# A multi-head graph attention stage: the running sum is scaled in place and added to by VectorE instead of TensorE and ScalarE

## What was changed

Before, VectorE wrote the rescaled sum to a buffer of its own (`kept_sums`), TensorE added it to the messages' product in PSUM with an identity matmul, and ScalarE copied the result back to the accumulator. After, VectorE rescales the accumulator in place, one step later than before, and at the end of the same step adds the product from PSUM to it. The product has two PSUM banks in turn; an unused bank is given up for the second.

```diff
-            kept_sums = sb(g, ph, "kept_sums", [P, 2, H * HW])
...
-        ps_p = pb(g, ph, f"ps_p_{kind}", [P, 512])
+        ps_p = [pb(g, ph, f"ps_p_{kind}{k}", [P, 512]) for k in range(2)]
...
@@ VectorE, first in the step
-                m5, f5 = n - 5, (u - 5) % 4
-                if has(m5, ITEMS):
-                    a5 = g.acc[:, ds(items.tile(m5), 1), 0:acc_w]
-                if multi and has(m5, ITEMS):
-
-                    E["factor"].wait(dve, m5)
-                    E["summed"].wait(dve, m5 - 1)
-                    a5h = a5.rearrange("p t (h c) -> p (t h) c", h=H)
-                    V.tensor_tensor(out=kept_sums[:, (u - 5) % 2].rearrange("p (h c) -> p h c", h=H), in0=a5h,
-                                    in1=factor[:, f5].unsqueeze(2).to_broadcast([P, H, HW]),
+                m6, f6 = n - 6, (u - 6) % 4
+                if has(m6, ITEMS):
+                    sums = g.acc[:, ds(items.tile(m6), 1), 0:acc_w]
+                if has(m6, ITEMS):
+
+                    E["factor"].wait(dve, m6)
+                    E["summed"].wait(dve, m6 - 1)
+                    by_head = sums.rearrange("p t (h c) -> p (t h) c", h=H)
+                    V.tensor_tensor(out=by_head, in0=by_head, in1=factor[:, f6].unsqueeze(2).to_broadcast([P, H, HW]),
                                     op=ALU.mult).then_inc(E["scaled"].sem, 1)
...
@@ VectorE, last in the step
+                if has(m6, ITEMS):
+                    E["partial"].wait(dve, m6)
+                    E["scaled"].wait(dve, m6)
+                    flat = sums.rearrange("p t c -> p (t c)")
+                    V.tensor_tensor(out=flat, in0=flat, in1=ps_p[m6 % 2][:, 0:acc_w], op=ALU.add)\
+                     .then_inc(E["summed"].sem, 1)
-            rolled(dve, ITEMS, U, 5, step)
+            rolled(dve, ITEMS, U, 6, step)
...
@@ TensorE
-                    E["summed"].wait(pe, m5 - 1)
+                    E["summed"].wait(pe, m5 - 2)
...
-                        T_.matmul(ps_p[:, 0:acc_w], lhs, rhs, start=(j == 0), stop=False)
-                    E["scaled"].wait(pe, m5)
-                    T_.matmul(ps_p[:, 0:acc_w], g.ident[:], kept_sums[:, p5], start=False, stop=True)\
-                      .then_inc(E["partial"].sem, 1)
+                        i = T_.matmul(ps_p[m5 % 2][:, 0:acc_w], lhs, rhs, start=(j == 0), stop=(j == J - 1))
+                    i.then_inc(E["partial"].sem, 1)
...
@@ ScalarE
-                if has(m5, ITEMS):
-                    E["partial"].wait(act, m5)
-                    S_.activation(g.acc[:, ds(items.tile(m5), 1), 0:acc_w].rearrange("p t c -> p (t c)"),
-                                  ps_p[:, 0:acc_w], ACT.Copy).then_inc(E["summed"].sem, 1)
```

More of the change, by code:

```diff
@@ L713, in edge_stage @@
         ps_q = pb(g, ph, f"ps_q_{kind}", [P, J, D])
-        ps_e = pb(g, ph, f"ps_e_{kind}", [P, 512])
         ps_a = pb(g, ph, f"ps_a_{kind}", [P, 512])
@@ L722, in edge_stage @@
         edge_max = ps_x[:, 0:J * H].rearrange("p (j h) -> p j h", j=J)
-        tail_q = ps_e[:, 0:J * TAIL].rearrange("p (j c) -> p j c", j=J)
         block = ph.enter_context(nc.Block())
```

## The computation

```python
e = (edge_attr @ We).reshape(E, heads, C)
key_e = k[src] + e
alpha = jnp.sum(q[dst] * key_e, axis=-1) / jnp.sqrt(C)
m = jax.ops.segment_max(alpha, dst, num_segments=N)
p = jnp.exp(alpha - m[dst])
denom = jax.ops.segment_sum(p, dst, num_segments=N)
w = p / (denom[dst] + 1e-16)
msg = (v[src] + e) * w[..., None]
agg = jax.ops.segment_sum(msg.reshape(E, heads * C), dst, num_segments=N)
```

## Where the time went without the edit

| | before |
|---|---|
| median of 3 runs | 7114.02 us (7105.61 to 7114.77) |
| profiled execution, its own time | 7102.89 us |
| its span | 7101.1 us |
| TensorE matmul, busy | 5824.0 us (82%) |
| VectorE, busy | 4501.7 us (63%) |
| ScalarE, busy | 3476.0 us (49%) |
| GpSimd, busy | 4776.4 us (67%) |

### Profiler output for the unedited kernel

One profiled execution on the slowest core, in us unless ns is written; L12 is line 12 of the kernel. 1 busy time (PEld: TensorE's weight loads), 2 busy tenths in 40 slices (PEclk: granted clock), 3 DMA queues, 4 the chain that ended last, 5 costly groups with the idle time before them and its releaser, 6 DMA issues. The chain is left out here.

```text
span 7101.1 us, 177491 instructions
## 1 busy us (share of the span) xinstructions
PE 5824.0 (82%) x40779; PEld 4553.3 (64%) x40779; DVE 4501.7 (63%) x12423; ACT 3476.0 (49%) x8557; POOL 4776.4 (67%) x4738
## 2 busy tenths in 40 slices
PE   3788888899866577777777878887889999999997
PEld 2677777778764366666677777774555555666666
DVE  4344445555567677788889999995444455555554
ACT  2334444445444455556666666663334444444442
POOL 0677777777773277777777777753777777777760
PEclk7778888898887778888888888888999999999999
DMA  2455556666543566666767777655445555555552
GB/s 79 126 143 145 149 151 157 159 164 168 137 92 90 175 186 190 189 191 195 197 198 201 203 204 202 197 166 149 108 109 112 115 117 119 123 123 122 122 117 63
DMA packets 1085570, 1056.98 MB, mean 149 GB/s; under 512 B 398825, under 2 KB 857245, under 8 KB 1084533
## 3 DMA queue, kind: packets, MB, share of 16 engines
q1 hardware_dynamic: 909364, 633.73, 33.1%
q0 software_dynamic: 175168, 411.90, 23.8%
HBM read 885.97 MB, written 159.07 MB: 147 GB/s over the span
## 5 line engine op out<-in xcount | busy, mean ns | idle before, releaser
L752 POOL DMA_INDIRECT ring_multi<-kv_rows,src_cols x1564 | 1777.6, 1137 | 596.4 <-issue 478.7
L1134 POOL DMA_INDIRECT ring_pool<-pool_rows,src_cols x1564 | 1478.4, 945 | 649.6 <-issue 474.4
L1134 POOL DMA_INDIRECT ring_single<-h_rows,src_cols x1564 | 1479.1, 946 | 563.1 <-issue 465.5
L1297 ACT ACTIVATE row_single<-ring_single 128x512 f32 x488 | 308.3, 632 | 1151.3 <-POOLq L1125 668.0
L1297 ACT ACTIVATE row_pool<-ring_pool 128x520 f32 x488 | 309.3, 634 | 1120.8 <-POOLq L1125 1110.4
L837 DVE TENSOR_TENSOR kv<-ring_multi,term_multi 128x1024 f32<-128x1024 f32 x488 | 598.3, 1226 | 322.5 <-POOLq L743 215.6
L924 PE MATMUL ps_p_multi<-message_multi,onehot 128*128 128x136 f32 x3904 | 697.0, 335 | 1.1 <-issue 1.1
L1214 DVE CUSTOM_DVE_ANT_0 masked_single<-mask_single,ps_s_single,start_single 128x512 f32<-128x512 bf16 x488 | 365.0, 748 | 502.8 <-PE ps_s_single L1245 453.9
L924 PEld LDWEIGHTS ps_p_multi<-message_multi,onehot 128*128 128x128 f32 x3904 | 648.0, 243 | 1.4 <-issue 1.4
L1263 PE MATMUL ps_p_pool<-row_pool,probT_pool 128*128 128x129 f32 x3904 | 625.4, 313 | 0.9 <-DVE probT_pool L1227 0.7
L1270 PE MATMUL ps_t_pool<-ident,prob_pool 128*128 128x128 f32 x1952 | 359.6, 315 | 308.5 <-ACT prob_pool L1311 308.1
(11 more groups left out here) (224 smaller groups left out, 12333.2 us busy)
## 6 DMA issues: line engine op xcount, KB each, us to landing
term_multi<-edge_terms SPq DMA_DIRECT2D x488, 256.0 KB
edge_terms<-edge_term SPq DMA_DIRECT2D x391, 256.0 KB
dst_pool<-in_dst_rows SPq DMA_DIRECT2D x488, 128.0 KB
dst_multi<-in_dst_rows SPq DMA_DIRECT2D x488, 128.0 KB
dst_single<-in_dst_rows SPq DMA_DIRECT2D x488, 128.0 KB
query_multi<-query_parts SPq DMA_DIRECT2D x488, 96.0 KB
cols<-query_cols SPq DMA_DIRECT2D x488, 64.0 KB
ring_pool<-pool_rows,src_cols POOLq DMA_INDIRECT x1564
```

The lines of the kernel that those rows point to most:

```text
L752: pool.indirect_dma_start(out=ring[:, u, j, :], out_offset=None, in_=rows, in_offset=bass.IndirectOffsetOnAxis(ap=g.src_cols[:, c:c + 1], ...
L1134: pool.indirect_dma_start(out=ring[:, u, j, :], out_offset=None, in_=rows, in_offset=bass.IndirectOffsetOnAxis(ap=g.src_cols[:, c:c + 1], ...
L1297: S_.activation(row[:, (u + ahead) % U, :, 0:copied], in_ring(items, u, -ahead, 0, copied), ACT.Copy)\
```

## A guess before measuring

The prediction took gathers to bound the multi-head stage early and VectorE from about 4000 us. Losses of 56, 15 and 10 us made 81 us, taking 7114 us to 7195 us, range 7155 to 7235 us.

## On the chip

Run time went up by 1.4%.

The median went from 7109.54 us (6 runs of the kernel before) to 7206.62 us (7197.23 to 7218.54, 6 runs): a ratio of 1.0136, 95% interval 1.0123 to 1.0149. The change costs 97 us.

The account below looks back on a forecast made before the run.

Parts of the forecast that it names:

- VectorE is the limit late in the stage, the gathers early: Multi-head stage: early it waits for the gathers, 5.25 us a step; from about 4000 us VectorE limits, 4.47 us a step.
- Removing the identity product and the ScalarE copy brings nothing: Each step loses one TensorE product and one ScalarE copy; neither engine releases VectorE late in the stage, so no gain.
- The prediction's rival: TensorE/ScalarE turn-around holds VectorE; removing product and copy shortens late steps by 0.2 us, giving 7078 us; faster by over 0.2%: 0.05.
- The add costs 0.31 us a step: Late multi-head steps: the new VectorE add's full 0.29 us plus a little for the semaphore, 4.47 us becoming 4.78 us.
- Address arithmetic behind a short operation: After the short add at the step's end, address arithmetic no longer hidden by the 0.69 us reduction could add some; unsized.
- Early on the gathers hide the add, and a busier VectorE may slow them: Before 3600 us gathers hide the add, apart from an estimated 10 us; gathers slowed by busier VectorE could add some, unsized.
- 56 us after 4000 us: From 4000 us to the multi-head stage's end, about 180 steps pay 0.31 us each.
- 15 us from 3600 to 4000 us: Multi-head stage, 3600 to 4000 us: 43 steps pay 0.14 us each and 44 pay 0.21 us.
- 10 us for the rest: Estimate for bunches of multi-head steps without a new block and the last steps, where gathers do not hide the add.

## Review

### Why the prediction was right in its sum and where two of its steps were off

The main cause of the measured 97 us is the new VectorE add and the wait that it puts in front of the next rescale: without the add the kernel took 7101.19 us, 0.9993 of the time before, and with it a step that VectorE bounds takes 4.94 us instead of 4.47 us. The time of 7207 us lies near the predicted 7195 us in part by luck, as two errors cancelled.

**VectorE is the limit late in the stage, the gathers early: right for the kernel before.** From 4200 to 4400 us the twelve instructions took 4.94 us a step, the eleven 4.47 us, and no wait of VectorE there is on TensorE. From 2800 to 3200 us VectorE waited 70.4 us for gathered blocks in the kernel before; in the kernel after only 4.0 us, so there VectorE set the pace from 2800 us on.

**Removing the identity product and the ScalarE copy brings nothing: right.** With both loads put back beside the new add the kernel took 7202.17 us, 1.0138 of the time before, against 1.0136 without them. The prediction's rival, that VectorE's turn-around with TensorE and ScalarE holds the late step, is settled too: with the product, the copy and the new add all absent a late step took 4.45 us against 4.47 us.

**The add costs 0.31 us a step: too small.** This is the step that failed. The prediction counted the add's 0.29 us and 0.02 us for the semaphore. The runs show 0.47 to 0.48 us a step. The next rescale starts 0.50 us after the add: 0.29 us of the add and 0.21 us idle, in which the signal arrives, the sequencer computes the rescale's address (its row stands at 4405.1 us, the add's end at 4405.02 us), and the instruction starts. Address arithmetic behind a short operation had been named as a possible addition; it is not that by itself. An independent operation of the same size in the same place, for which nothing waits, cost 0.21 us a step (4.68 us) and made the kernel 1.0090 of the time before; the sequencer then computed the rescale's address ahead of that operation, 0.7 us before the rescale started. The wait is needed to expose it. With the add moved ahead of the 0.69 us reduction the idle time was gone, and a late step took 4.62 us.

The Trainium skill, "VectorE: DVE Perf Modes", section "The DRAIN you can't avoid", found that in a chain of eight copies on VectorE a semaphore after each costs nothing extra. The Trainium skill, same page, section "Rules for kernel authors", advises for chained operations to minimize their count and not the semaphores. The first does not carry over to these short operations: with a wait between two operations of 0.29 us they start 0.50 us apart, without one 0.21 us, and the measurement decides. The count matters too, as the 0.21 us a step of the independent operation shows.

**Early on the gathers hide the add, and a busier VectorE may slow them: wrong in its sign.** For the independent operation the first half held: from 2600 to 3400 us that kernel did 154.4 steps against 155.2 before, with gathers of 1.13 us. But the kernel after did 158.8 steps there, and from 2600 to 3600 us a gather took 1.02 us instead of 1.12 us on average. This gave 3.7 steps, 18 us, back. The timelines show where it comes from. First the kernel before, then the kernel after:

```profile
3004.03 1.23 DVE L837 TENSOR_TENSOR kv<-ring_multi,term_multi 128x1024 f32<-128x1024 f32 x1 [0.31 <-issue]
3004.50 1.57 POOL L752 DMA_INDIRECT ring_multi<-kv_rows,src_cols  x1 [0.30 <-issue]
```

```profile
3007.97 0.95 POOL L749 DMA_INDIRECT ring_multi<-kv_rows,src_cols  x1 [0.30 <-issue]
3008.09 1.23 DVE L833 TENSOR_TENSOR kv<-ring_multi,term_multi 128x1024 f32<-128x1024 f32 x1 [0.31 <-issue]
3009.23 0.95 POOL L749 DMA_INDIRECT ring_multi<-kv_rows,src_cols  x1 [0.30 <-issue]
```

A gather issued 0.47 us into the key/value add took 1.57 us; one issued just ahead of the same add, and one issued at its end, took 0.95 us. Counted over the timeline from 2800 to 3200 us, 64 of 274 gathers took over 1.2 us before and 22 of 291 after. With the add ahead of the reduction 131 of 270 did, 60 of them begun within the key/value add and 71 just ahead of the rescale, at about 1.22 us each; that kernel took 7176.95 us. A gather and its pause last 0.95 + 0.30 = 1.25 us, and four of them 5.0 us, which is close to the new step of 4.95 us, so that the gathers would keep their place in the step, mostly outside the bad spot. That last sentence is argued from the timelines; no run shifted the gathers alone. It is not VectorE's busy time that counts: from 2800 to 3000 us it rose from 157 to 177 us while the gathers grew shorter. By the Trainium skill, "SBUF — State Buffer", section "SBUF: two separate sides", a VectorE operation with two SBUF inputs and a GpSimd operation that reads SBUF hold a port pair exclusively, whichever starts first. The pattern above agrees for the gather that starts second. It does not for the gather that starts 0.12 us ahead of the key/value add, as neither is lengthened (0.95 and 1.23 us). The traces do not show the port, so the reason for the longer gathers stays open.

**The sum.** The prediction had 56 us after 4000 us, 15 us from 3600 to 4000 us and 10 us for the rest. In steps of 4.95 us the measured account is 114 us lost from 3400 to 4800 us, 78 us of it after 4000 us, and 18 us won from 2600 to 3400 us. A term too small by a third and an unforeseen gain partly cancelled, so that the 81 us forecast stood near the 97 us measured.

### What to carry to other kernels

Where one engine bounds a stage, an operation moved onto it costs its spacing to the next instruction, here 0.21 us for 0.29 us of work, and if the next instruction waits for its result, also the rest of its duration and the release, here 0.29 us more. Put the result's reader at least one longer operation behind the writer: here a 0.69 us reduction between the two took the idle time away, though other gathers grew longer and the kernel still took 1.0098 of the time before. Look at the sequencer's rows to see when the reader's address is computed. Before crediting an engine with relief, check that the bounding engine ever waits for it: here it did not, and taking a product and a copy away gained nothing.

### What the runs showed of the hardware

A wait between two successive operations of the same VectorE left 0.21 us of idle time at the release, with the 57 ns register operation inside it. Without such a wait the sequencer computed the address ahead of the operation in front. The time of an indirect gather's issue on GpSimd depends on the moment at which it falls in VectorE's step: 0.95 us, or 1.57 us for one that begins 0.47 us into a VectorE add of 128 x 1024 that reads two SBUF tiles, or 1.22 us for one that begins 0.12 us ahead of a rescale of 128 x 136. So the mere order of the add and the reduction moved the mean of the gathers from 2600 to 3600 us between 1.02 and 1.17 us. A VectorE operation more in each step does not by itself do it: the independent one left the mean at 1.13 us, against 1.12 us before.
